# Windowed attention of a six-stage decoder kernel: softmax packed on 128 partitions, first chunk opened within the stage before

### What is the reference?

```python
def _L1_attn_ref(x, w_qkv, w_out, b_out):
    import jax, jax.numpy as jnp
    import numpy as np
    HEADS = 8
    KS = 4
    ST = 2
    B, L, C = x.shape
    H = HEADS
    Dh = C // H
    scale = C ** (-0.5)
    qkv = x @ w_qkv
    starts = jnp.arange(0, L - KS + 1, ST)
    idx = starts[:, None] + jnp.arange(KS)[None, :]
    win = qkv[:, idx]
    q, k, v = jnp.split(win, 3, axis=-1)
    N = starts.shape[0]
    q = q.reshape(B, N, KS, H, Dh)
    k = k.reshape(B, N, KS, H, Dh)
    v = v.reshape(B, N, KS, H, Dh)
    dots = jnp.einsum('bnqhd,bnkhd->bnhqk', q, k) * scale
    attn = jax.nn.softmax(dots, axis=-1)
    o = jnp.einsum('bnhqk,bnkhd->bnqhd', attn, v)
    o = o.reshape(B, N, KS, C)
    y = o @ w_out + b_out
    out = jnp.zeros((B, L, C), dtype=x.dtype)
    out = out.at[:, idx.reshape(-1), :].add(y.reshape(B, N * KS, C))
    return out
# x = layernorm(x + _L1_attn_ref(x, ...))
```

### What was edited?

- Head sums: each group of 32 tokens gets 8 partitions of its own, by four matmuls that accumulate with four different 0/1 matrices, so scores lie on all 128 partitions with 32 columns; the softmax reads them from PSUM without a copy. The eight PSUM banks are one tensor.
- Weights are spread by 32-partition matmuls into four banks at once, for offsets 4, 5, 0, 1 together and 2, 3 afterwards.
- GpSimd no longer takes part in the softmax or adds pairs of values; VectorE does the former, and TensorE projects all six products. GpSimd adds bias to x ahead, and VectorE adds that to the projection.
- The first chunk's projections, products and head sums are issued within the last chunk of stage 2.
- In stage 1 the last tail of stage 0 comes after the first scores and in later steps. Some table loads move, and the loop of stage 3 is unrolled.

```diff
@@ -48,7 +48,8 @@
         return ctx.enter_context(nc.semaphore(name))
-    bank = [ctx.enter_context(nc.psum_tensor(f"bank{k}", [P, 512], F32)) for k in range(8)]
+    banks = ctx.enter_context(nc.psum_tensor("banks", [P, 8 * 512], F32))
+    bank = [banks[:, 512 * k:512 * k + 512] for k in range(8)]
     xT = sb("xT", [P, TOKENS])
...
@@ -162,12 +163,8 @@
         hook = nothing
         for front, pre, tail, opening in zip(fronts, pres, tails, openings):
             front(0, hook, lambda piece: pre(1, piece))
...
+            for c in range(1, NCH - 1):
+                front(c, lambda part: tail(c - 1, part), lambda piece: pre(c + 1, piece))
             front(NCH - 1, lambda part: tail(NCH - 2, part), opening)
...
@@ -331,24 +328,29 @@
     take = carve(0)
     lq = take(CHUNK)
     lk = take(SEQS * (SEQ + 4)).rearrange("p (b t) -> p b t", b=SEQS)
-    lv = take(SEQS * (SEQ + 4)).rearrange("p (b t) -> p b t", b=SEQS)
+    BLOCKS, BLOCK = 16, 32
+    lv = take(BLOCKS * (BLOCK + 4)).rearrange("p (s t) -> p s t", s=BLOCKS)
     qk = take(6 * CHUNK).rearrange("p (o n) -> p o n", o=6)
...
+    win = take(8 * BLOCK).rearrange("p (w o t) -> p w o t", w=2, o=4)
+    win_flat = win.rearrange("p w o t -> p (w o t)")
+    wmax, wden, winv3 = (take(2 * BLOCK).rearrange("p (w t) -> p w t", w=2) for _ in range(3))
     wv = take(6 * CHUNK).rearrange("p (o n) -> p o n", o=6)
-    wvs = take(3 * CHUNK).rearrange("p (o n) -> p o n", o=3)
-    head_spread = const("head_spread").rearrange("p (k n) -> p k n", k=4)
+    x_bias3 = [take(CHUNK).rearrange("p (k n) -> p k n", k=TILES) for _ in range(NCH)]
+    bias3 = take(P)
+    s_b3, s_xb3 = sem("bias_by_position"), sem("x_plus_bias")
+    head_sum = const("head_sum").rearrange("p (s n) -> p s n", s=4)
+    head_spread = const("head_spread").rearrange("p (s n) -> p s n", s=4)
+    sums3 = bank[4][:, 0:6 * BLOCK].rearrange("p (o t) -> p o t", o=6)
+    spread3 = banks[:, 0:4 * CHUNK].rearrange("p (s n) -> p s n", s=BLOCKS)
+    OFFSETS = (4, 5, 0, 1, 2, 3)
     s_z3, s_q3, s_c3, s_qk, s_hs3 = (sem("kv_edges_zero"), sem("qkv_projected"), sem("qkv_copied"), sem("qk_products"),
                                             sem("head_sums"))
     s_wm, s_wx, s_we, s_ws, s_wi, s_wn, s_wa = (sem("window_max"), sem("window_less_max"), sem("window_exp"), sem("window_sum"),
                                                 sem("window_inverse"), sem("window_weights"), sem("window_added"))
...
+    s_sp, s_wv, s_po3 = sem("weights_spread"), sem("weighted_values"), sem("windows_projected")
+    in_ab = const_sb[:, where_c["in_a"][0]:where_c["in_a"][0] + 2 * BLOCK].rearrange("p (w n) -> p w n", w=2)
+    s_wl, s_wb = sem("window_log_sum"), sem("window_bounds")
...
@@ -588,29 +590,18 @@
         def tail2(c, part):
             pass
...
         def front3(c, hook, nxt):
...
                 pool.memset(lv, 0.0).then_inc(s_z3, 1)
-                pool.wait_ge(s_w2, 9 * NCH)
+                for n in range(NCH):
+                    pool.wait_ge(s_b3, 1)
+                    wait(pool, s_x, 2 * NCH + n + 1)
+                    pool.tensor_tensor(x_bias3[n], cols(n).rearrange("p (k n) -> p k n", k=TILES),
+                                       bias3.unsqueeze(1).to_broadcast([P, TILES, P]), ALU.add).then_inc(s_xb3, 1)
                 pool.memset(vx4_all, 0.0).then_inc(s_z4, 1)
                 pool.memset(max4_all, 0.0).then_inc(s_z4, 1)
...
...
@@ -709,7 +700,8 @@
         def tail0(c, part):
             if part == 0:
-                load_set(act, EXP_LN_SET)
+                if not is_last(c):
+                    load_set(act, EXP_LN_SET)
                 wait(act, s_ss, c + 1)
...
@@ -740,12 +732,12 @@
         def front1(c, hook, nxt):
             if is_first(c):
+                load_set(act, EXP_LN_SET)
                 act.wait_ge(s_p1, 3)
...
                 pre1(0, 1)
-                hook(0)
...
@@ -774,11 +766,11 @@
                 if i < 8:
                     wait(act, s_sb, 8 * c + i + 1)
                     act.activation(prob[i % 3], prob[i % 3], ACT.Exp).then_inc(s_e, 1)
-                if i == 1 and not is_first(c):
+                if i == 1:
                     hook(0)
-                if i == 2:
+                if i == (5 if is_first(c) else 2):
                     hook(1)
-                if i == 5:
+                if i == (7 if is_first(c) else 5):
                     hook(2)
...
@@ -831,35 +823,33 @@
                     load_set(act, SILU_SET)
                 if n == 7:
                     nxt(1)
+                if n in (2, 6):
+                    nxt(n)
+            nxt(8)
...
             if part == 2:
-                norm_act_rstd(act, 2 * NCH + c)
+                norm_act_rstd(act, 2 * NCH + c, load=not is_last(c))
...
                     wait(act, s_qk, 6 * c)
-                    src = bank[2 + n][:] if n == 0 else bank[2 + n][:].rearrange("p (b t) -> p b t", b=SEQS)
+                    src = bank[4][:] if n == 0 else bank[6][:].rearrange("p (b t) -> p b t", b=SEQS)
                     act.activation(dst, src, ACT.Copy, scale=128.0 ** -0.5 if n == 0 else 1.0).then_inc(s_c3, 1)
             if piece == 1:
                 wait(act, s_q3, 3 * c + 3)
                 wait(act, s_wv, 6 * c)
...
+                v = bank[5 if c else 6][:].rearrange("p (b t) -> p b t", b=SEQS)
+                halves = lv.rearrange("p (b i) t -> p b i t", i=2)
+                act.activation(halves[:, :, 0, 2:BLOCK + 4], v[:, :, 0:BLOCK + 2], ACT.Copy)
+                act.activation(halves[:, :, 1, 0:BLOCK + 2], v[:, :, BLOCK - 2:], ACT.Copy).then_inc(s_c3, 1)
             if piece == 3:
-                for n in range(2):
-                    wait(act, s_wx, 2 * c + n + 1)
-                    act.activation(win[:, n], win[:, n], ACT.Exp).then_inc(s_we, 1)
+                wait(act, s_wx, 2 * c + 2)
+                act.activation(win_flat, win_flat, ACT.Exp).then_inc(s_we, 1)
             if piece == 4:
...
@@ -867,24 +857,24 @@
                 wait(act, s_wl, c + 1)
                 act.activation(winv3, winv3, ACT.Exp, scale=-1.0).then_inc(s_wi, 1)
-        def front3(c, hook, nxt):
-            if is_first(c):
-                load_set(act, EXP_LN_SET)
+        def opening3(piece):
+            if piece == 2:
                 act.wait_ge(s_z3, 2)
                 pre3(0, 0)
...
+            if piece == 6:
+                pre3(0, 1)
+            if piece == 8:
+                load_set(act, EXP_LN_SET)
+                pre3(0, 3)
+        def front3(c, hook, nxt):
+            hook(1)
+            if is_first(c):
+                pre3(0, 4)
             nxt(0)
-            if not is_first(c):
-                hook(1)
-            nxt(2)
+            hook(2)
             nxt(1)
             nxt(3)
-            if not is_first(c):
-                hook(2)
             nxt(4)
...
@@ -1023,11 +1014,11 @@
             if part == 1:
                 norm_act_square(act, 5 * NCH + c)
             if part == 2:
-                norm_act_rstd(act, 5 * NCH + c)
+                norm_act_rstd(act, 5 * NCH + c, load=not is_last(c))
         setup_act()
-        stage5(stage4(run(act, [front0, front1, front2, front3], [no_pre, pre1, pre2, pre3], [tail0, tail1, tail2, tail3], [nothing, opening2, nothing, opening4])))
+        stage5(stage4(run(act, [front0, front1, front2, front3], [no_pre, pre1, pre2, pre3], [tail0, tail1, tail2, tail3], [nothing, opening2, opening3, opening4])))
...
@@ -1369,6 +1359,9 @@
                 advance(R_OPS)
         def front2(c, hook, nxt):
+            if is_first(c):
+                dve.wait_ge(s_po1, NCH)
+                dve.tensor_scalar(bias3, const("windows"), bcen[:, 1:2], None, ALU.mult).then_inc(s_b3, 1)
             hook(0)
...
@@ -1395,7 +1388,10 @@
                 if n == 5:
                     hook(1)
                 advance(5)
+                if n in (4, 5, 6):
+                    nxt(n)
             advance(R_OPS)
+            nxt(8)
...
@@ -1407,68 +1403,81 @@
             if part == 1:
                 norm_dve_scale(dve, t, c)
+        def products(c, first, last):
+            q = lq.rearrange("p (b m i) -> p b m i", b=SEQS, i=2)
+            wait(dve, s_c3, 3 * c + 2)
+            wait(dve, s_hs3, c)
+            for o in range(first, last):
+                k = lk[:, :, o:o + 63:2].unsqueeze(3).to_broadcast([P, SEQS, SEQ // 2, 2])
+                dve.tensor_tensor(qk[:, o].rearrange("p (b m i) -> p b m i", b=SEQS, i=2), q, k, ALU.mult).then_inc(s_qk, 1)
+        def opening3(piece):
+            if piece in (4, 5, 6):
+                products(0, 2 * piece - 8, 2 * piece - 6)
+            if piece == 8:
+                pre3(0, 1)
+                pre3(0, 2)
         def pre3(c, piece):
             if piece == 0:
...
+                products(c, 0, 6)
             if piece == 1:
-                wait(dve, s_hs_read, 2 * c + 2)
+                wait(dve, s_hs3, c + 1)
                 for n, a in enumerate((2, 0)):
```

(172 more changed lines are left out.)

91 lines of the change are left out of this document (1 added, 90 removed).

### What does the profiler show before the change?

The page is one execution under the profiler, slowest core; times in us unless marked ns, Lnnn a source line. Parts: engine busy times, 40 slices in busy tenths (PEclk is TensorE's granted clock), DMA queues, the critical chain, the costliest instruction groups (busy, mean ns, idle before and its releaser), DMA issues.

```text
span 782.2 us, 18700 instructions
## 1 busy us (share of the span) xinstructions
PE 712.6 (91%) x7706; PEld 374.3 (48%) x7706; DVE 472.1 (60%) x1102; ACT 396.5 (51%) x731; POOL 108.6 (14%) x103
## 2 busy tenths in 40 slices
PE   6899999997999979999976769999999799999996
PEld 3354545453655643444425445555566444444342
DVE  0663353525687857667557885566665476646772
ACT  2737473744767754424442233655654434555464
POOL 1280221211000000000014445211110000000000
PEclk9999999998999979999978999999999899999998
DMA  8400000000000004441300000000000000007530
GB/s 349 173 4 0 3 1 3 0 4 1 3 2 2 2 13 98 109 97 46 77 2 1 0 0 1 3 4 3 3 4 4 2 0 0 1 0 188 169 109 27
DMA packets 11634, 29.44 MB, mean 38 GB/s; under 512 B 1112, under 2 KB 1240, under 8 KB 11032
## 3 DMA queue, kind: packets, MB, share of 16 engines
q1 hardware_dynamic: 11552, 28.27, 12.4%
HBM read 27.02 MB, written 1.25 MB: 36 GB/s over the span
## 4 chain that ended last, share of the span: by engine, by line
PE 67%; DVE 14%; ACT 8%; issue 7%; DMA 2%; POOL 1%; DVEq 0%; SPq 0%; ACTq 0%
PE bank L1803 5%; PE bank L2335 4%; PE bank L1834 4%; PE bank L2345 3%; PE bank L2394 3%; PE bank L2385 3%; PE bank L2048 3%; PE bank L2036 3%; PE bank L2041 3%; PE bank L2170 2%; PE bank L1847 2%; PE bank L2231 2%; PE bank L2235 2%; PE bank L2177 2%; DVE sb_rowmax L1175 2%
## 5 line engine op out<-in xcount | busy, mean ns | idle before, releaser
L1803 PE MATMUL bank<-sb_xT,sb_arena 128*128 128x512 f32 x128 | 59.2, 611 | 6.9 <-DMA sb_arena<-w 6.9
L921 ACT ACTIVATE sb_arena<-bank 128x512 f32<-128x512 f32 x64 | 34.8, 606 | 49.3 <-PE bank L2201 49.3
L1493 DVE TENSOR_REDUCE sb_rowmax<-bank 128x4 f32<-128x512 f32 x64 | 41.2, 686 | 23.6 <-PE bank L2192 23.6
L650 ACT ACTIVATE sb_arena<-bank 128x512 f32<-128x512 f32 x64 | 36.1, 600 | 29.2 <-PE bank L1803 29.1
L1097 DVE TENSOR_TENSOR sb_arena<-bank,sb_arena 128x512 f32<-128x512 f32 x32 | 21.0, 687 | 46.0 <-PE bank L1847 46.0
L825 ACT ACTIVATE sb_arena<-bank 128x512 f32<-128x512 f32 x36 | 21.5, 598 | 48.8 <-PE bank L2036 46.8
L565 POOL TENSOR_TENSOR sb_arena<-sb_la,sb_consts 128x1024 f32<-128x1024 f32 x16 | 31.4, 1972 | 91.0 <-PE bank L1834 71.0
L1803 PEld LDWEIGHTS bank<-sb_xT,sb_arena 128*128 128x128 f32 x128 | 24.9, 196 | 38.1 <-issue 36.4
L2036 PE MATMUL bank<-sb_xT,sb_w 128*128 128x512 f32 x72 | 37.9, 609 | 0.0
L2048 PE MATMUL bank<-sb_arena,sb_w 128*128 128x512 f32 x72 | 36.1, 601 | 1.6 <-DVE sb_arena L1394 1.4
L2041 PE MATMUL bank<-sb_xT,sb_w 128*128 128x512 f32 x72 | 37.0, 595 | 0.0
(11 more groups left out here) (328 smaller groups left out, 1586.6 us busy)
## 6 DMA issues: line engine op xcount, KB each, us to landing
sb_arena<-weights_by_expert SPq DMA_DIRECT2D x16, 512.0 KB, 8.1
sb_w<-weights_by_expert SPq DMA_DIRECT2D x32, 256.0 KB, 3.5
sb_w<-w SPq DMA_DIRECT2D x1, 2646.5 KB, 22.3
sb_w<-w SPq DMA_DIRECT2D x1, 1736.0 KB
sb_consts<-consts SPq DMA_DIRECT2D x1, 1275.0 KB, 10.7
sb_arena<-w SPq DMA_DIRECT2D x2, 512.0 KB, 6.0
sb_ctxT<-ctx SPq DMA_DIRECT2D x1, 1024.0 KB, 12.5
out<-sb_xT SPq DMA_DIRECT2D x4, 256.0 KB, 3.4
```

The source lines that it names most:

```text
L650: act.activation(BC[:, n, :], bank[(4, 5, 0, 1)[n % 4]][:], ACT.Copy).then_inc(s_vev, 1)
L921: act.activation(probT4[k % 2][:, g].rearrange("p b j q -> p (b j q)"), by_key[g][:], ACT.Exp).then_inc(s_e4, 1)
L1493: dve.tensor_reduce(rowmax4[k % 2][:, 4 * g:4 * g + 4], bank[n][:].rearrange("p (j t) -> p j t", j=4), AX, ALU.max).then_inc(s_mx4, 1)
L1803: pe.matmul(bank[(4, 5, 0, 1)[n % 4]][:], bc_w_tiles[:, n, :], cols(c), start=True, stop=True).then_inc(s_v, 1)
```

### How fast was the old version?

| | |
|---|---|
| time, median of 3 runs | 783.79 us (778.82 to 784.41) |
| profiled execution: its time, its span | 783.95 us, 782.2 us |
| mean granted TensorE clock | 0.965 |
| busy: TensorE matmul, VectorE, ScalarE, GpSimd | 712.6, 472.1, 396.5, 108.6 us |
| last matmul of stage 2 (L2048) ends | 393.7 us |
| first weights spread (L2110) begins, by the chain of waits | 414.5 us |
| residual sums of chunks 1 and 2 (L1468) in that chain | 439.6, 458.3 us |

### What was expected?

Stage 3 was taken as bound by a chain from engine to engine; 8 us from later chunks, 9.5 from the opening, 3 from the norm and 2 from clock and table load were summed as 22 us, giving 762 us, range 751 to 773.

### What happened to the run time?

Change in run time: -2.8%.

| | before | changed |
|---|---|---|
| time, median | 783.45 us (4 runs, 778.82 to 784.41) | 760.53 us (4 runs, 756.48 to 765.01) |
| ratio | | 0.9718, 95% interval 0.9678 to 0.9758 |
| profiled execution: span, granted clock | 782.2 us, 0.965 | 761.7 us, 0.973 |

What follows compares the result with a forecast made beforehand.

Steps and rivals of the forecast that it cites:

- the opening's term: Stage 3's first chunk, opened in stage 2: spread about 4 us after stage 2 instead of 20.5, stage 2 lengthened 7; 9.5 us gained.
- That the stage was bound by a chain and not by an engine: Stage 3: a chain passing from engine to engine sets the time; TensorE busy 14.73, VectorE 15.92 of 18.70 us in a later chunk.
- A chunk of 16.3 us instead of some 19, 8 us in three: Stage 3's later chunks: the chain of spread and projections, head sums and softmax falls to 16.3 us, three times, 8 us gained.
- Its 4 us of softmax: Later chunk of stage 3: softmax takes 4 us of the forecast 16.3 us chain.
- Its 4.5 us of head sums: Later chunk's chain in stage 3: head sums counted at 4.5 us; 192 passes at an estimated 25 ns were put at 4.8.
- its 8 us of spread and projections: Later chunk's chain in stage 3: 8 us; spread falls from 5.9 to about 2 us, output projection rises by two matmuls.
- The strongest way to a slower kernel: Head sums in stage 3: small passes cost 80 ns each instead of 25, 15 us a chunk; stage 2 would end at 808 us.
- The products at 0.68 us once GpSimd is silent: Stage 3's later chunks: without GpSimd beside VectorE, the six products take some 0.68 us, not 1.0 us.
- Stage 0's norm behind the first scores of stage 1, 3 us: Start of stage 1: the moved norm fills part of TensorE's 2.99 us wait; 3 us with the chain before it.
- 2 us from a denser stage at full clock and from the table load at the end: Denser stage at full clock and the end's table load: together they give 2 us.

### Why was the prediction right, and where it was not?

The time was forecast at 762 us, within 751 to 773, and came out at 760.53 us, from 783.45. The forecast gain of 22 us (its terms add up to 22.5) met the measured 22.9 although hardly a term was right for the reason given: the later chunks gained more than forecast, the last chunk lost, which was not foreseen, and the opening's term was right for another reason. That the total fits so well is in part luck.

The main cause is that stage 3's softmax became short and took less from VectorE. Before, a chunk of 18.7 us had 15.9 us of VectorE's work, and its waits for ScalarE were the rest. The change took 4.8 us of that work away. Scores on 128 instead of 32 partitions give each softmax operation a quarter of the columns, so VectorE's softmax fell from 5.3 to 2.5 us although it took over GpSimd's multiplications. And the six products of queries and keys fell from 6.0 to 3.7 us, since GpSimd no longer multiplies beside them. From the exponentials to the spread of the weights it takes 2.6 us where it took 6.8, and TensorE has 3.7 us of projections to do meanwhile, so it does not wait; its own 13.6 us of work now set the chunk of 14.6 us. The profiled pair gained 9.6 us from stage 2's first matmul to stage 3's first spread and 13.0 us in the three chunks after it.

With unused operations that bring the softmax of the changed kernel back to its old number of columns the kernel took 795.64 us (one execution), and a chunk 8.4 us more. So the changed order of stage 3 depends on the short softmax. With only GpSimd's multiplications moved to VectorE in the kernel before, and nothing packed, the kernel took 776.32 us, against 779.17 us with only the loop written out. At full clock that one move brought a chunk from 18.7 to 16.3 us, over half of the way to 14.6. The chunk behind it lost 0.9 us at a lower clock, and in all the move brought some 4 of the 21 us that the change gained between stage 2's first matmul and the last spread. In the opening, from the first maximum to the first spread, the move alone brought 9.3 us to 7.9; the changed kernel, opened behind stage 2, takes 3.4. The rest came with the packed form, its cheaper spread (2.3 us of TensorE a chunk for 5.9) and the new order of the stage together; their shares were not measured apart. Writing the loop out left the chunks at 58.8 us for three.

- That the stage was bound by a chain and not by an engine: half right. TensorE was busy for 79% of a chunk and did not bind it. But VectorE worked 15.9 of 18.7 us, and the chain of waits through such a chunk holds only VectorE and ScalarE. GpSimd's multiplications, on 3.2 us of the softmax's way, are not in it; they cost by slowing the products. After the change the chain lies on TensorE, busy for 93%.
- A chunk of 16.3 us instead of some 19, 8 us in three: right in direction, too small. It was 15.3 instead of 19.6 on average (14.6 instead of 18.7 at full clock), 13.0 us in three. The sum added up a chain that no longer decides. Its 4 us of softmax cost nothing, as they run behind the projections. Its 4.5 us of head sums were 2.1: I estimated 25 ns for a pass of 32 columns, and 192 passes took 11 ns each. And its 8 us of spread and projections are 12.5 us, all that TensorE does and waits for in a chunk besides the head sums. These misses partly cancel. The strongest way to a slower kernel, 80 ns for a pass, was far off (and by its own terms it gives 804 us, not 808).
- The products at 0.68 us once GpSimd is silent: right, 685 ns. And it counts: where GpSimd's multiplications alone were moved to VectorE, the products fell by 2.3 us and the full-clock chunk by 2.4, although VectorE had 2.1 us of multiplications on top. In the new form the same slowing costs less. With GpSimd adding beside the products they took 1270 ns, and the two chunks that it touched took 2.6 us more, since VectorE has room there (11.1 us of work in 14.6).
- The first chunk opened within stage 2, 9.5 us gained: the number was right (9.6), the reason wrong. With the opening put back behind stage 2, the first spread came 116.0 us after stage 2's first matmul, with it inside 116.3; the whole kernel took 764.18 us, too near to 760.53 to tell apart. I subtracted 7 us that stage 2 would lengthen by, but credited the remaining gain to the overlap; it belongs to the shorter way to the first spread, which makes the opening 11.1 us long even after stage 2, where it was 20.8. Within stage 2 the opening adds 8.5 us, for TensorE was already busy nearly all the time there, and its head sums stop for 2.13 us in their midst for nothing that the profile shows, behind which the clock is 0.59 for 3 us:

```profile
392.02 0.45 PE L2096 MATMUL banks<-sb_arena,sb_consts 128*32 128x32 f32 x30 [2.13 <-issue]
```
```profile
392.00:395.00 3.00, 2.98 (x33) 1.41 (x33) 0.00 (x0) 0.59 (x1) 0.00 (x0) 0.59 0.00 0
```

- Stage 0's norm behind the first scores of stage 1, 3 us: stage 2 began 3.5 us earlier in the profiled pair. With the norm put back ahead of them, stage 1 was 1.6 us longer than in the changed kernel, and over nine traces the two places of the norm lie 1.9 us apart; the rest of the 3.5 us differs between executions. By the traces the term was too large by about a third to a half. The whole kernel took 765.77 us with the norm put back, 5.2 us more, which the traces explain only in part.
- 2 us from a denser stage at full clock and from the table load at the end: wrong. Stage 5 took 165.7 us in both. And in the last chunk the clock cost time: there is no next chunk to work on, TensorE waits 2.70 us for four weighted values, its clock falls to 0.50, and the projections run at half speed until about 461 us. With three unused matmuls in that wait, the clock stayed at 1.00 and the stretch from the last spread to stage 4's first scores took 13.5 instead of 17.7 us. I had counted every chunk as alike and left out what the last one has no work for. From the last spread to stage 5 the change gives back 5.6 us, 5.2 of them up to the end of stage 3's last projection (17.8 us instead of 12.6). Filling the wait returned 4.3 there, but only 2.0 were left at the start of stage 5, as stage 4 took 2.2 us longer in that trace; two stops of TensorE of 1.2 and 1.0 us with no releaser fall in it. The kernel with the wait filled took 759.10 us, too near to 760.53 to call it faster.

The Trainium skill states in "TensorE: Matmul & The Clock Gate", section "HAM oscillation — how this bites in real kernels", that a TensorE that waits between groups of matmuls falls back to the 1.2 GHz level and that keeping it busy avoids this. By that rule the trace agrees: 0.50 behind the wait of 2.70 us, 1.00 with it filled.

### What carries over to other kernels?

Where a short stage bounces between engines, count the columns per operation in its chain: data on a quarter of the partitions has four times the columns in each step, and small matmuls that accumulate into packed partitions can be far cheaper than what they save (here 2.1 us of TensorE a chunk). Look which engine the chain of waits lies on, before and after: work of another engine beside it can cost by slowing it, and once the chain is short, a different engine sets the pace, so a sum of the old chain's steps no longer gives the time. Before overlapping an opening with the stage ahead, look whether TensorE is already full there; if so, only its waits can be won, not its work. And judge the last round by itself: it lacks the filler of the others, and here filling a wait of 2.70 us took 4.3 us off the stretch, as the clock fell behind that wait.

### What did the runs show of the hardware?

- In the changed kernel 192 matmul passes of 128 rows by 32 columns, into four partition groups in turn, were 2.1 us busy at full clock: 11 ns a pass. Before the change 56 passes of 128 columns into the same four groups were 2.0 us busy, 36 ns a pass.
- Where VectorE and GpSimd both read two operands from SBUF, VectorE was slowed: its operation of 512 columns took 1270 ns with GpSimd adding beside it (1266 ns an addition of 512 columns), instead of 685 ns. VectorE's operations of the same size with one operand in PSUM were not slowed: four took 2.48 us beside GpSimd and 2.48 us without it. The Trainium skill, "SBUF — State Buffer", section "SBUF: two separate sides", has the two engines share one pair of ports, locked for the whole instruction, where VectorE has two inputs in SBUF and GpSimd reads there too. The trace agrees in both: 1270 ns with two inputs in SBUF, no change with one in PSUM.
- A series of small head-sum matmuls stopped for 2.13 us with no releaser in the profile, and with the opening put back behind stage 2 for 1.22 us. Where such stops come from is open.
